# Panel ends and first columns of a Householder tridiagonalisation, and eigenvectors from ratios of leading and trailing minors

### What is the reference?

```python
def _L2_gnn_ref(features, A, W1, b1, W2, b2):
    deg = jnp.sum(A, axis=0) + jnp.sum(A, axis=1) - jnp.diagonal(A)
    d_inv_sqrt = jnp.where(deg > 0, jax.lax.rsqrt(deg), 0.0)
    L = jnp.diag(deg) - A
    L_norm = d_inv_sqrt[:, None] * L * d_inv_sqrt[None, :]
    _, U = jnp.linalg.eigh(L_norm)
    agg = jnp.einsum('mn,bnd->bmd', U.T, features)
    h = jax.nn.relu(agg @ W1 + b1)
    out = h @ W2 + b2
    return jnp.einsum('nm,bmd->bnd', U, out)
```

### What does the change do?

Panel ends: the turning of the two factors uses TensorE's transposes in place of matmuls, and the second of the two copies goes to VectorE. The norm and the reflector of the next panel's first column are formed before the panel end in place of after it (`norm`, `reflector`, `step_first`). In each step the wait for `ug` moves from `panel_w` to the splitting of the next column, and waits in `sum_c` and, for the first block, in `split_first` go.

Eigenvectors: in place of pivots, minors are built by a three-term recurrence, with both directions side by side in one operand of 2 x 4 columns, so that a row takes two products and an addition. After each 16 rows the numbers are scaled by a power of two, and four operations on 128 to 136 columns (`finished`) make the pivots and their reciprocals of a block of 16 rows while the next block runs. The later scans read the new layout.

```diff
@@ -778,9 +778,12 @@
                 def leading(r, b):
                     v.wait_ge(S['x'], r)
                     v.tensor_tensor(red[:, 1:2], XR[:, b:b+1, 0], ident[:, r%P:r%P+1], ALU.mult).then_inc(S['alp'], 1)
+                def leading_again(r, b):
+                    v.tensor_tensor(red[:, 1:2], XR[:, b:b+1, 0], ident[:, r%P:r%P+1], ALU.mult).then_inc(S['alp'], 1)
                 def split_first(r, kb):
                     c = slice(kb, 4)
-                    v.wait_ge(S['x'], r)
+                    if kb or r==1:
+                        v.wait_ge(S['x'], r)
                     v.tensor_tensor(XR[:, c, 1], XR[:, c, 0], XH[:, c, 1], ALU.subtract).then_inc(S['xr'], 1)
                 def split_second(r, kb):
                     c = slice(kb, 4)
@@ -790,7 +793,6 @@
                     c = slice(kb, 4)
                     NB = 4-kb
                     v.wait_ge(S['yu'], r)
-                    v.wait_ge(S['ug'], r)
                     v.scalar_tensor_tensor(out=flatP[:, c, 2*j+1:2*j+65:63],
                             in0=flatP[:, c, 2*j:2*j+1].broadcast_to([P, NB, 2]), scalar=upd[:, 2, 2*j:2*j+1],
                             in1=y[:, c].unsqueeze(2).broadcast_to([P, NB, 2]), op0=ALU.mult,
@@ -858,7 +860,6 @@
                             upd[:, 0, 0:2*j].unsqueeze(1).broadcast_to([P, 4-kb, 2*j]), ALU.mult).then_inc(S['prodc'], 1)
                 def sum_c(r, kb, j):
                     c = slice(kb, 4)
-                    v.wait_ge(S['ac'], pcount(r))
                     v.wait_ge(S['prodc'], pcount(r))
                     v.tensor_reduce(c_[:, c], prodc[:, c, 0:2*j+1], AX.X, ALU.add).then_inc(S['c'], 1)
                 def matvec_sum(r, kb, j):
@@ -875,7 +876,7 @@
                     v.tensor_tensor(z[:, c], zs[:, c], sumg[:, c], ALU.add).then_inc(S['z'], 1)
                 def dot_uz(r, kb, j):
                     c = slice(kb, 4)
-                    if kb==3 or kb and not j:
+                    if kb==3 and j:
                         v.wait_ge(S['u'], r)
                     elif j:
                         v.wait_ge(S['z'], pcount(r))
...
+                def reflector(r, kb):
+                    sign(r)
+                    signed_norms(r)
+                    twice_lead(r)
+                    reciprocals(r)
+                    half_root(r)
+                    refined(r)
+                    inverses(r)
+                    vector_u(r, kb)
+                    factor(r)
+                    scaled_x(r, kb)
+                def step_first(r, kb):
+                    matvec_sum(r, kb, 0)
+                    dot_uz(r, kb, 0)
+                    scaled_z(r, kb)
+                    vector_y(r, kb, 0)
+                    half_yu(r, kb)
                 def step(r, kb, j):
-                    if kb==0:
+                    if j==0:
+                        step_first(r, kb)
+                    elif kb==0:
...
@@ -1034,13 +1054,16 @@
                     next_column(r, kb)
                     if r==510:
                         leading(511, 3)
+                        v.wait_ge(S['ug'], r)
+                    elif kb==0:
+                        leading(r+1, (r+1)//P)
+                        v.wait_ge(S['ug'], r)
+                        split_first(r+1, kb)
+                        split_second(r+1, kb)
                     else:
-                        if kb==0:
-                            leading(r+1, (r+1)//P)
-                            split_first(r+1, kb)
-                        else:
-                            split_first(r+1, kb)
-                            leading(r+1, (r+1)//P)
+                        split_first(r+1, kb)
+                        v.wait_ge(S['ug'], r)
+                        leading_again(r+1, (r+1)//P)
                         split_second(r+1, kb)
                     panel_w(r, kb, j)
                 def end(i):
@@ -1048,6 +1071,8 @@
                     q = slice(kb*P, 512)
                     NB = 4-kb
                     B = blocks(i)
+                    v.wait_ge(S['tr'], i+1)
+                    v.tensor_copy(WVT[:, q], upd[0:64, 1, q]).then_inc(S['trd'], 1)
...
+                reflector(1, 0)
                 for i in range(NPAN):
                     for r in range(first(i), last(i)+1):
                         step(r, i//4, r-first(i))
                     if i<NPAN-1:
+                        reflector(first(i+1), (i+1)//4)
                         end(i)
...
+                def step(r, kb, j):
+                    c = slice(kb, 4)
+                    if j:
+                        norm(r, kb, j)
...
                     a.wait_ge(S['tr'], i+1)
-                    a.copy(VWT[:, q], upd[0:64, 0, q])
-                    a.copy(WVT[:, q], upd[0:64, 1, q]).then_inc(S['trc'], 1)
+                    a.copy(VWT[:, q], upd[0:64, 0, q]).then_inc(S['trc'], 1)
...
+                norm(1, 0, 0)
                 for i in range(NPAN):
                     for r in range(first(i), last(i)+1):
                         step(r, i//4, r-first(i))
+                    if i<NPAN-1:
+                        norm(first(i+1), (i+1)//4, 0)
                     diagonals(i)
...
                 def step(r, i, j):
                     kb = i//4
-                    if j==0 and i:
+                    if j:
+                        norm(r)
+                    elif i:
                         t.wait_ge(S['dg'], i)
-                    norm(r)
...
                     for nb in range(kb, 4):
-                        t.matmul(upd[0:64, 0, nb*P:(nb+1)*P], PNL[:, nb, 0, :], ident[:], start=True, stop=True)
-                        mm = t.matmul(upd[0:64, 1, nb*P:(nb+1)*P], PNL[:, nb, 1, :], ident[:], start=True, stop=True)
+                        t.transpose(upd[0:64, 0, nb*P:(nb+1)*P], PNL[:, nb, 0, :], ident[:])
+                        mm = t.transpose(upd[0:64, 1, nb*P:(nb+1)*P], PNL[:, nb, 1, :], ident[:])
                     mm.then_inc(S['tr'], 1)
                     t.wait_ge(S['trc'], i+1)
+                    t.wait_ge(S['trd'], i+1)
                     for nb in range(kb, 4):
                         t.matmul(upd[:, nb, kb*P:], VWT[:, nb*P:(nb+1)*P], WVT[:, kb*P:], start=True,
                                 stop=True).then_inc(S['upd'], 1)
...
                     if i<NPAN-1:
+                        norm(first(i+1))
                         end(i)
...
-        Qp = sb('Qp', [P, 512, 4])
-        Qm = sb('Qm', [P, 512, 4])
-        Rp = sb('Rp', [P, 512, 4])
-        Rm = sb('Rm', [P, 512, 4])
+        Q = sb('Q', [P, 512, 2, 4])
+        R2 = sb('R2', [P, 512, 2, 4])
+        Z = sb('Z', [P, 2, 18, 2, 4])
+        tt = sb('tt', [P, 2, 4])
+        mm_ = sb('mm', [P, 2, 2, 4])
+        MG = sb('MG', [P, 16], I32)
+        MX = sb('MX', [P, 8])
+        SC = sb('SC', [P, 8])
         G1 = flat(T['wihT'][:]).rearrange('p (k g) -> p k g', g=4)
+        gd_, rec = [flat(T['wihT'][:])[:, 136*q:136*q+136].rearrange('p (r c) -> p r c', c=8) for q in range(2)]
...
-                for i in range(511):
-                    b = 511-i
-                    if i:
-                        v.wait_ge(fwd, 3*i)
-                    v.reciprocal(Rp[:, i, :], Qp[:, i, :]).then_inc(fwd, 1)
-                    if i:
-                        v.wait_ge(bwd, 3*i)
-                    v.reciprocal(Rm[:, b, :], Qm[:, b, :]).then_inc(bwd, 1)
-                    v.wait_ge(fwd, 3*i+1)
-                    v.scalar_tensor_tensor(out=Qp[:, i+1, :], in0=Rp[:, i, :], scalar=ME2[:, i:i+1],
-                            in1=Ct[:, i+1, :], op0=ALU.mult, op1=ALU.add).then_inc(fwd, 1)
-                    v.wait_ge(bwd, 3*i+1)
-                    v.scalar_tensor_tensor(out=Qm[:, b-1, :], in0=Rm[:, b, :], scalar=ME2[:, b-1:b],
-                            in1=Ct[:, b-1, :], op0=ALU.mult, op1=ALU.add).then_inc(bwd, 1)
-
-                    v.wait_ge(fwd, 3*i+2)
-                    v.tensor_scalar(Qp[:, i+1, :], Qp[:, i+1, :], TINY, None, ALU.add).then_inc(fwd, 1)
-                    v.wait_ge(bwd, 3*i+2)
-                    v.tensor_scalar(Qm[:, b-1, :], Qm[:, b-1, :], TINY, None, ALU.add).then_inc(bwd, 1)
-                v.wait_ge(fwd, 3*511)
-                v.wait_ge(bwd, 3*511)
-                L(v.tensor_tensor(G1, Qp[:], Qm[:], ALU.add))
+                def both(t, a, b):
+
+                    if a==b:
+                        return t[:, a:a+1]
+                    if a<b:
+                        return t[:, a:b+1:b-a]
+                    return t[:, a:(b-1 if b else None):b-a]
+                def product(i):
+
+                    k, r = i//16, i%16
+                    w = both(ME2, i-1 if i else 0, 511-i if i else 510)
+                    w = w.broadcast_to([P, 2]) if w.shape[1]==1 else w
+                    v.tensor_tensor(mm_[:, i%2], Z[:, k%2, r], w.unsqueeze(2).broadcast_to([P, 2, 4]),
+                            ALU.mult).then_inc(cross, 1)
+                def finished(k, part):
+
```

(113 more changed lines are left out.)

### What did one profiled run look like?

How to read it: one execution, slowest core, us unless ns; L and a number is a source line. 1 busy time by engine, 2 the same in 40 slices (tenths; PEclk the granted TensorE clock), 3 DMA queues, 4 the chain that set the end, 5 groups by cost and what they waited for, 6 DMA issues and landing times. The chain is left out here.

```text
span 4445.4 us, 79264 instructions
## 1 busy us (share of the span) xinstructions
PE 3284.1 (74%) x22490; PEld 2441.6 (55%) x22490; DVE 3459.4 (78%) x22975; ACT 1769.1 (40%) x6970; POOL 102.3 (2%) x185
## 2 busy tenths in 40 slices
PE   5787787777777777766665878877677008999998
PEld 5677676676666666666563544544335004555554
DVE  8898898898889888877778888888899993333332
ACT  2333343333333333343343555555475001444443
POOL 0000000000000000000000000000010000010010
PEclk5555555555555555555555988998899558999999
DMA  3000000000000000000000000000000000000000
GB/s 99 2 2 2 2 2 2 2 2 2 2 1 1 1 1 1 1 1 1 1 1 1 1 1 1 1 1 1 1 1 1 1 0 19 5 5 5 10 5 10
DMA packets 15184, 22.26 MB, mean 5 GB/s; under 512 B 622, under 2 KB 10395, under 8 KB 14235
## 3 DMA queue, kind: packets, MB, share of 16 engines
q1 hardware_dynamic: 14746, 17.20, 1.3%
HBM read 10.90 MB, written 6.29 MB: 4 GB/s over the span
## 5 line engine op out<-in xcount | busy, mean ns | idle before, releaser
L1228 PE MATMUL hh_redc<-hh_rc,g_ones 128*128 128x1 f32 x1020 | 298.9, 362 | 387.2 <-DVE hh_rc L884 387.2
L1198 PEld LDWEIGHTS hh_yps<-hh_XR,g_ag 128*128 128x128 bf16 x11469 | 510.9, 116 | 2.0 <-DVE g_ag L1083 2.0
L1228 PEld LDWEIGHTS hh_redc<-hh_rc,g_ones 128*128 128x128 f32 x1020 | 255.3, 311 | 455.4 <-DVE hh_rc L884 455.4
L1149 ACT ACTIVATE hh_ry<-hh_z,g_ident 128x1 f32<-128x1 f32 x510 | 150.2, 295 | 868.1 <-DVE hh_z L875 850.0
L1198 PE MATMUL hh_yps<-hh_XR,g_ag 128*128 128x3 bf16 x11469 | 417.7, 167 | 1.9 <-DVE g_ag L1083 1.9
L1231 PE MATMUL hh_upd<-hh_ry,g_ones 128*128 128x2 f32 x1020 | 284.6, 349 | 120.5 <-DVE hh_ry L896 110.4
L1231 PEld LDWEIGHTS hh_upd<-hh_ry,g_ones 128*128 128x128 f32 x1020 | 255.6, 311 | 149.0 <-issue 148.3
L616 PE MATMUL p_gate<-p_hs,g_wihT 128*128 128x256 f32 (+2 forms) x624 | 319.5, 619 | 16.2 <-DVE p_hh L473 9.1
L1194 PE MATMUL hh_redb<-hh_red,g_ones 128*128 128x2 f32 x1022 | 285.1, 349 | 59.2 <-ACT hh_sqa L1135 42.8
L1653 DVE TENSOR_TENSOR g_YT<-ew_C,ew_PR 128x56 f32<-128x56 f32 x1280 | 276.9, 216 | 41.7
L532 ACT ACTIVATE p_ga<-p_gate,g_bl 128x256 f32<-128x256 f32 (+2 forms) x312 | 175.7, 565 | 332.9 <-PE p_gate L618 227.7
(11 more groups left out here) (473 smaller groups left out, 8181.7 us busy)
## 6 DMA issues: line engine op xcount, KB each, us to landing
out_dram<-p_ob SPq DMA_DIRECT2D x16, 256.0 KB, 2.3
g_V<-in_adj_dram SPq DMA_DIRECT2D x1, 1024.0 KB, 5.2
lstm_weights<-g_wihT SPq DMA_DIRECT2D x1, 1024.0 KB, 4.0
lstm_weights<-g_whhT SPq DMA_DIRECT2D x1, 1024.0 KB, 6.0
g_wihT<-lstm_weights SPq DMA_DIRECT2D x1, 1024.0 KB, 4.8
g_whhT<-lstm_weights SPq DMA_DIRECT2D x1, 1024.0 KB, 6.9
g_w<-in_L_gnn_W_dram SPq DMA_DIRECT2D x1, 512.0 KB
su_w<-in_L_gnn_W_dram SPq DMA_DIRECT2D x2, 128.0 KB
```

What stands on the lines that cost most here:

```text
L1198: mm = t.matmul(yps[:, 3*mb:3*mb+3], Ab[:, k, nb, mb*P:(mb+1)*P], XH[:, nb, 1::2], start=(nb==kb and k==0), stop=(nb==3 and k==2))
L1228: t.matmul(redc[:, j:j+1], ones[:], rc[:], start=True, stop=True).then_inc(S['redc'], 1)
```

### What were the times without the change?

| what | value |
|---|---|
| time, median of 3 (lowest to highest) | 4447.5 us (4443.95 to 4450.15) |
| the profiled execution's own time, its span | 4447.06 us, 4445.4 us |
| VectorE busy | 3459.4 us, 78% |
| TensorE busy | 3284.1 us, 74% |
| ScalarE busy | 1769.1 us, 40% |
| first and last start of the recurrence's L2068 | 3238.4 and 3587.2 us |
| busy from 3438 to 3538 us: VectorE, TensorE, ScalarE | 100.00, 0.00, 0.00 us of 100.00 |
| busy from 30 to 2280 us (Householder): VectorE, TensorE, ScalarE | 1910.09, 1667.90, 835.01 us of 2250.00 |
| granted TensorE clock from 30 to 2280 us | 0.50 |

### Did it help?

The edit saved 2.9% of the run time.

The kernel after takes 4317.9 us (median of 4, 4317.1 to 4318.9) against 4445.7 us before in the same comparison: 0.9711 of it, 95% interval 0.9695 to 0.9728, 128 us less.

A forecast was written before the change was run, and what follows sets the result against it. VectorE alone was taken to pace the eigenvector recurrence, through a ring of dependent operations. Gains of 115 (recurrence) + 10 (panel ends) + 15 (first steps) + 5 (waits) = 145 us gave 4302 us, range 4262 to 4345.

The forecast's parts named there:

- The forecast of 0.41 us a row: Eigenvector recurrence: two dependent links, product and sum, second product between them; 512 rows take 209 us instead of 350.
- the four links in turn: Eigenvector recurrence, strongest way to end slower: four serial operations a row at 0.2 us, 410 us, about 4504 us in all.
- The block work: Eigenvector recurrence: 128 operations of `finished` at about 0.1 us each beyond what the ring's idle time hides, 12 us.
- The scalings: Eigenvector recurrence: 31 scalings at about 0.45 us each, 14 us.
- The moved waits: Householder steps: the waits mostly stand where TensorE's sums arrive later anyway; 5 us gained.
- Panel ends: Turning and copies at panel ends: 2 us gained with four blocks, 1 with three, none with two, small loss with one; about 10 us.
- The first step behind a panel end: Last split to dot product: loses norm and reflector, about 1.5 us gained with one block, 0.4 with four; about 15 us.
- The sum: Whole kernel: recurrence 115, panel ends 10, first steps 15, moved waits 5 make 145 us gained, 4302 us.

### Why was the prediction right, and where it was off?

**The cause of the outcome.** The kernel fell from 4445.7 to 4317.9 us, and 100 of the 128 us come from the recurrence for the eigenvectors, whose rows now wait for two operations in turn instead of three: 0.40 us a row against 0.69. With only this stage changed the kernel took 4347.3 us. That it is the waiting in turn and not the number of operations was shown by leaving out one of the two directions in the kernel before: with three operations a row instead of six the recurrence took 345.2 us against 349.7, where half the row would have been 175 (the kernel took 4447.95 us against 4448.2; two memsets that the run adds made up for the 4.5 us). The forecast of 0.41 us a row, two links of 0.20 us with the second product hidden between them, held; the four links in turn that were named as the way to end slower did not come. Not all of the 0.29 us is the missing link: the three old ones took 0.23, 0.26 and 0.20 us from start to start, so that three of 0.20 would have made 0.60. By that estimate 0.20 us a row come from the link that went, and 0.09 from the reciprocal and the multiply-add giving way to shorter operations; no run separates the two. The Trainium skill ("VectorE: DVE Perf Modes", Rules for kernel authors) advises for chained operations to minimise their count, not the semaphores. For the operations that wait for each other the measurement agrees, two in place of three; taken as the count of all operations on the engine it does not, since half of them moved a row by 0.01 us only. Nor is a semaphore always free here: one wait too many cost the panels about 10 us, as told below.

**The block work was mis-sized.** The forecast gave the 128 operations that turn minors into pivots 12 us, 0.1 us each, as if all kinds cost alike. The recurrence took 249.7 us and not 235, and what made it longer are the 32 reciprocals: on 136 columns one takes 0.995 us, the next row's product starts 1.00 us behind the sum instead of 0.20, and that row takes 1.14 us instead of 0.40. With additions in place of the reciprocals the kernel took 4294.75 us, 23 us less than after the change. The other three kinds, of 0.22 to 0.28 us, mostly fit into the idle time between two rows: the product behind them starts 0.02 to 0.09 us later. By the starts in the trace the block work took about 30 us in place of 12: 23 for the reciprocals, 5 to 6 for the other three kinds, and 1 for the last block, which has no rows beside it. The other rows made up for about 4 of these 18 us, with 0.40 us instead of 0.41. The old recurrence's reciprocals had only 4 columns (0.18 us), so their width did not show. The Trainium skill ("VectorE: DVE Perf Modes", First, the fixed hardware budget) says that the reciprocal is an iterative division with a repeat count of 8. The trace agrees so far as a reciprocal on 136 columns takes 0.995 us where an addition takes 0.22.

**The scalings** after each 16 rows were put at 0.45 us each; the next product starts 0.58 us behind a block's last sum instead of 0.20, 0.38 us more. That held.

**The moved waits** were put at 5 us, on the ground that TensorE's sums arrive later anyway. The insides of the panels, from the second step of a panel to its last, lost 9.0 us: 6.1 and 3.8 while four and three blocks of 128 columns were left, no gain with two and one. The step that failed is taking the waits as standing where TensorE is late: one of them, for a copy of ScalarE that had long arrived, stood on VectorE's own chain and delayed a sum by 0.07 us in every step with four or three blocks, of which about 0.04 us reached the step's time. With two and one blocks the sum starts 0.08 and 0.07 us behind the operation in front of it whether the wait is there or not. With that wait alone put back the kernel took 4328.5 us, 10.6 us more. The wait that moved to the splitting of the next column showed no effect: with the one wait put back the insides took 2127 us, where they had taken 2125 before the change and 2116 after it.

**Panel ends.** The forecast was 10 us up to the last operation that splits the matrix: 2 us gained with four blocks, 1 with three, none with two, a small loss with one, because VectorE now forms the next reflector before it copies. The traces show 2.0, 1.0, 0.1 and a loss of 1.0 us wherever the clock was the same in both. Yet the sum was 3.6 us. The step that failed is one that the forecast did not spell out: it took TensorE's granted clock in the panel ends as 0.50 throughout. Three of fifteen panel ends of the kernel before ran update matmuls at a raised granted clock (0.94 over five of them in the one looked at; 0.59 us a matmul instead of 1.06 with four blocks), and were 2.1, 2.1 and 1.6 us shorter for it; with transposes none did. With matmuls put back in place of the transposes alone, two panel ends again ran at 1.00, the level of 2.4 GHz, and the others at 0.50, that of 1.2 GHz; all fifteen together still took 6.0 us more than with transposes. The Trainium skill ("TensorE: Matmul & The Clock Gate", Part 4: PE-mode transpose) says that the faster clock doesn't engage for transposes; the traces agree: no raised panel end in the traces with transposes, two or three of fifteen in those with matmuls. Since the transposes of the first panel end also took 1.9 us where the matmuls took 3.7, the runs don't tell whether their kind or their length kept the clock down.

**The first step behind a panel end** was put at 15 us gained, since it loses its norm and reflector, 1.5 with one block and 0.4 with four. The traces show 16.2 us in all, 1.65 with one block and 0.39 with four. That held.

**The sum** came out 16 us off, 129 us by the traces instead of 145: the recurrence with its reciprocals (15 us) and the panel ends (6.4 us, 5.7 of them the clock) on one side, the waits (4 us) and the first steps (1 us) on the other. Misses of opposite sign thus made the total look better than its terms.

### What carries over to other kernels?

In a serial recurrence on one engine, count the operations that wait for each other, at the start-to-start distance of a dependent pair in the trace (0.20 us here for operations of 0.17); what fits between them is nearly free, and leaving it out gained 0.01 us a row. Work to be put into such gaps is priced by its own kind and width: a row for the same operation on 4 columns says nothing of its price on 136. And when matmuls are replaced by something lighter, look at the granted clock of what follows them, in every repetition of the stage and not in one.

### What did the runs show of the hardware?

- A reciprocal on VectorE took 0.178 us on 4 columns and 0.995 us on 136, so 6.2 ns for each further column; an addition took 0.17 us on 4 and 0.22 to 0.23 us on 136.
- A second wait in front of a VectorE operation, for an event long past, moved its start by 0.07 us (0.11 us behind its neighbour instead of 0.04), but moved nothing where the operation in front of it was another (0.07 to 0.08 us with and without).
- The granted clock rose in some panel ends of one execution and not in others with the same instructions, and behind transposes in none (two or three of fifteen in each of four traces with matmuls, none of fifteen in each of three with transposes).
